# Low-rank product folded into rounded weights, and norms done tile by tile at the end of four layers

### What does this kernel compute?

```python
x = x + film_xattn(ln(x), ctx)   # A: top-k attention -> film, s4d convolution, gelu MLP, layernorm at the end
x = x + self_attn(ln(x))         # B: 16 heads, rotary, causal
x = x + qat_lora_ffn(ln(x))      # C: below
x = x + cross_attn(ln(x), ctx)   # D: 8 heads of 64 over 4096 context tokens
x = x + latent_attn(ln(x))       # E: selection, three branches
x = x + experts(x)               # F: 16 experts

def fake_quant_weight(w):
    scale = jnp.max(jnp.abs(w)) / 127
    return jnp.clip(jnp.round(w / scale), -128, 127) * scale
def qat_lora_linear(x, W, b, A, B):      # rank 16, SCALING = 2
    return x @ fake_quant_weight(W).T + b + SCALING * ((x @ A.T) @ B.T)
h = gelu(qat_lora_linear(x, W_fc, b_fc, A_fc, B_fc))          # 256 -> 1024
h = qat_lora_linear(h, W_proj, b_proj, A_proj, B_proj)        # 1024 -> 256
# end of A:   xt = xt + gelu(ln(xt)*g + b @ W1 + b1) @ W2 + b2;  return ln(xt) * g_out + b_out
```

### Which lines change?

The norm stages before B, C, D and E go. Each layer ahead of them now adds its residual tile by tile, and measures, normalises, turns and copies each tile while the next ones are computed. The root is taken as exp(-0.5 ln(var + eps)) per tile. The weights of the second feed-forward layer are loaded in the convolution stage; there too the low-rank product 2 * A.T B.T is computed for both matrices. VectorE rounds the weights during the film MLP and adds the low-rank product to them, so the second layer is a plain MLP. Self attention's weights are loaded during the film MLP, those of the latent layer at the start of selection.

```diff
 def convolution_stage(nc, m, a, kf, zf, fo, y, k_mlp, f, delta):
...
             def _(sp):
                 sp.dma_start(fb[:], a["c_fb"]...).then_inc(landed, 16)
+                ffn_loads(a, f, sp)
                 mlp_loads(a, k_mlp, sp)
             def _(pe):
+                pe.wait_ge(f.lora_landed, LORA_LOADS)
+                for c in range(DC + HC):
...
+                    ins = nc.tensor.transpose(ap_[:, c // 4 % 2, c % 4 * P:(c % 4 + 1) * P], src, m.ident[:])
...
+                for n in range(8):
...
+                    if n < 4:
+                        ins = nc.tensor.matmul(dp[:, n % 2, :], aT[:, n // 2, :], f.b1l[:, n % 2 * BANK:(n % 2 + 1) * BANK],
+                                               start=True, stop=True)
+                    else:
+                        for c in range(2):
+                            ins = nc.tensor.matmul(dp[:, n % 2, c * D:(c + 1) * D], aT[:, DC + 2 * (n - 4) + c, :],
+                                                   f.b2l[:], start=True, stop=True)
+                    ins.then_inc(d_ready, 1)
                 pe.wait_ge(landed, 16)
                 for h in range(H):
                     pe.wait_ge(z_ready, DC * (h + 1))
...
+def second_products(nc, pe, m, k, hT, yp, y_ready, y_done, r):
+    for t in range(NT):
+        if t >= 2:
+            pe.wait_ge(y_done, t - 1)
...
+        ins.then_inc(y_ready, 1)
+        if t >= LAG:                      # LAG = 2
+            turn_tile(nc, pe, m, r, t - LAG)
+    for t in range(NT - LAG, NT):
+        turn_tile(nc, pe, m, r, t)
+
+def measure_tile(nc, dve, n, t, src):
+    nc.vector.bn_stats(n.stats[:, t, :], src).then_inc(n.stats_done, 1)
+    dve.wait_ge(n.stats_done, t + 1)
+    nc.vector.bn_aggr(n.agg[:, t, :], n.stats[:, t, :]).then_inc(n.var_ready, 1)
+
+def root_tile(nc, act, n, t, eps):
+    act.wait_ge(n.var_ready, t + 1)
+    nc.scalar.activation(n.logs[:, t:t + 1], n.agg[:, t, 1:2], ACT.Ln, bias=eps).then_inc(n.log_done, 1)
+    act.wait_ge(n.log_done, t + 1)
+    nc.scalar.activation(n.rstd[:, t:t + 1], n.logs[:, t:t + 1], ACT.Exp, scale=-0.5).then_inc(n.rstd_ready, 1)
+
+def normalise_tile(nc, dve, m, r, n, t, src):
+    dve.wait_ge(n.rstd_ready, t + 1)
+    nc.vector.tensor_scalar(m.xn[:, t, :], src, n.agg[:, t, 0:1], n.rstd[:, t:t + 1],
+                            ALU.subtract, ALU.mult).then_inc(r.normed_ready, 1)
+
+def turn_tile(nc, pe, m, r, t):
+    pe.wait_ge(r.normed_ready, t + 1)
+    if t >= 2:
+        pe.wait_ge(r.copied, t - 1)
+    for c in range(DC):
+        ins = nc.tensor.transpose(r.turned[:, t % 2, c * P:(c + 1) * P], m.xn[:, t, c * P:(c + 1) * P], m.ident[:])
+    ins.then_inc(r.turned_ready, 1)
...
+def film_mlp_stage(nc, m, a, k, f, s, y, delta):
...
+            def _(act):
+                gelus(nc, act, k, hT, hp, h_ready, h_done)
+                act.wait_ge(step, 1)
+                for t in range(NT + LAG):
+                    if t < NT:
+                        root_tile(nc, act, out, t, eps[:, 0:1])
+                    if 1 <= t <= NT:
+                        root_tile(nc, act, b, t - 1, eps[:, 0:1])
+                    if t >= LAG:
+                        copy_tile(nc, act, m, to, t - LAG)
+            def _(dve):
...
+                for n in range(2):
+                    link(v.tensor_scalar(flat[n], flat[n], inv[:, n:n + 1], ROUND, ALU.mult, ALU.add))
+                    link(v.tensor_scalar(flat[n], flat[n], -ROUND, QMAX, ALU.add, ALU.min))
+                    link(v.tensor_scalar(flat[n], flat[n], -QMAX - 1.0, scale[:, n:n + 1], ALU.max, ALU.mult))
+                    link(v.tensor_tensor(flat[n], flat[n], delta[:, n, :], ALU.add))
+                for t in range(NT + LAG):
+                    if t < NT:
+                        dve.wait_ge(y_ready, t + 1)
+                        v.tensor_tensor(y[:, t, :], y[:, t, :], yp[:, t % 2, 0:D], ALU.add).then_inc(y_done, 1)
+                        dve.wait_ge(y_done, t + 1)
+                        measure_tile(nc, dve, out, t, y[:, t, :])
+                    if 1 <= t <= NT:
+                        dve.wait_ge(out.rstd_ready, t)
+                        v.scalar_tensor_tensor(out=y[:, t - 1, :], ..., in1=k.gain[:], ...)
+                        dve.wait_ge(gained, t)
+                        v.scalar_tensor_tensor(out=m.x[:, t - 1, :], ..., in1=m.x[:, t - 1, :], ...)
+                        dve.wait_ge(x_done, t)
+                        measure_tile(nc, dve, b, t - 1, m.x[:, t - 1, :])
+                    if t >= LAG:
+                        normalise_tile(nc, dve, m, to, b, t - LAG, m.x[:, t - LAG, :])
...
+def ffn_stage(nc, m, a, f):      # no loads, no rounding, no low-rank products
+            def _(pe):
+                first_products(nc, pe, m, f, hp, h_ready, h_done)
+                second_products(nc, pe, m, f, hT, yp, y_ready, y_done, to)
+            def _(dve):
+                for t in range(NT + 1):
+                    if t < NT:
+                        dve.wait_ge(y_ready, t + 1)
+                        v.tensor_tensor(m.x[:, t, :], m.x[:, t, :], yp[:, t % 2, 0:D], ALU.add).then_inc(y_done, 1)
+                        dve.wait_ge(y_done, t + 1)
+                        measure_tile(nc, dve, d, t, m.x[:, t, :])
+                    if t >= 1:
+                        normalise_tile(nc, dve, m, to, d, t - 1, m.x[:, t - 1, :])
...
 def rotary_attention_stage(nc, m, k):        # five of eight output tiles are made inside the loop, three after it
                 values(QUADS - 1)
+                for t in range(len(out_at)):
+                    turn_tile(nc, pe, m, to, t)
...
                     v_.tensor_tensor(x, x, src, ALU.add).then_inc(out_done, 1)
+                    dve.wait_ge(out_done, outs.index((b, t)) + 1)
+                    measure_tile(nc, dve, c_norm, b * TPB + t, x)
```

More of the change, by code:

```diff
@@ L84, in __call__, with __init__ @@
         self.eng.wait_ge(self.sem, self.n)
+class Parts:
+    def __init__(self, hold):
+        self.hold, self.at = hold, 0
+    def __call__(self, *dims, rows=P):
+        n = math.prod(dims)
+        flat = self.hold[0:rows, self.at:self.at + n]
+        self.at += n
+        names = [f"d{i}" for i in range(len(dims))]
+        return flat.rearrange(f"p ({' '.join(names)}) -> p {' '.join(names)}", **dict(zip(names, dims)))
 class Persistent:
@@ L91, in __init__ @@
         self.x = st.sb("x", [P, NT, D])
-        self.xnT = st.sb("xnT", [P, DC, N])
+        self.xnT, self.xn = st.sb("xnT", [P, DC, N]), st.sb("xn", [P, NT, D])
         self.ident = st.sb("ident", [P, P])
@@ L1171, in _ @@
                         ins.then_inc(b_ready, 1)
+            @block.scalar
+            def _(act):
+                for r in range(3):
+                    n = min(4, DC + HC - 4 * r)
+                    act.wait_ge(a_ready, r + 1)
+                    nc.scalar.copy(aT[:, 4 * r:4 * r + n, :], ap_[:, r % 2, 0:n * P].rearrange("r (c p) -> r c p", c=n)
+                                   ).then_inc(a_done, 1)
+                for n in range(8):
+                    act.wait_ge(d_ready, n + 1)
+                    nc.scalar.mul(delta[:, n // 4, n % 4 * BANK:(n % 4 + 1) * BANK], dp[:, n % 2, :],
+                                  LORA).then_inc(d_done, 1)
+                act.wait_ge(d_done, 8)
             @block.vector
@@ L1263, with __init__ @@
 class SelfKeep:
[L1266 to L1270, removed]
+    def __init__(self, st, hold):
+        part = Parts(hold)
+        self.wq, self.wk, self.wks = (part(DC, CC * P) for _ in range(3))
+        self.wv, self.wo = part(DC, D), part(2, D)
+        self.tabqc, self.tabs = part(2, T), part(T)
+        self.chunks = part(2, 4, P)
         self.qk_landed, self.v_landed, self.landed = st.sem("qk_landed"), st.sem("v_landed"), st.sem("landed")
@@ L1472, in _ @@
                     project_out(b, t, proj[:, n % 2, 0:D])
+                for t in range(len(out_at), NT):
+                    turn_tile(nc, pe, m, to, t)
             @block.vector
@@ L1528, in _ @@
                         combine(i - 1)
+                for t in range(len(out_at)):
+                    normalise_tile(nc, dve, m, to, c_norm, t, m.x[:, t, :])
                 combine(QUADS - 1)
@@ new lines, in _, with first_products @@
+                for t in range(len(out_at)):
+                    copy_tile(nc, act, m, to, t)
+                for t in range(len(out_at), NT):
+                    root_tile(nc, act, c_norm, t, eps[:, 0:1])
+                    if t > len(out_at):
+                        copy_tile(nc, act, m, to, t - 1)
+                copy_tile(nc, act, m, to, NT - 1)
+                act.wait_ge(to.copied, NT)
+LAG = 2
+def first_products(nc, pe, m, k, hp, h_ready, h_done):
+    HALVES = N // BANK
+    for f in range(HC):
+        for h in range(HALVES):
+            i = f * HALVES + h
+            if i >= 4:
+                pe.wait_ge(h_done, i - 3)
+            for c in range(DC):
```

(173 more changed lines are left out.)

240 lines of the change are left out of this document (90 added, 150 removed).

### What did one profiled run look like?

The page is one execution under the profiler, slowest core; times in us unless marked ns, Lnnn a source line. Parts: engine busy times, 40 slices in busy tenths (PEclk is TensorE's granted clock), DMA queues, the critical chain, the costliest instruction groups (busy, mean ns, idle before and its releaser), DMA issues. The chain is left out here.

```text
span 3030.7 us, 59768 instructions
## 1 busy us (share of the span) xinstructions
PE 2503.3 (83%) x24642; PEld 1681.2 (55%) x24642; DVE 1569.4 (52%) x3391; ACT 1051.2 (35%) x1300; POOL 862.2 (28%) x485
## 2 busy tenths in 40 slices
PE   6686877477668849689999999999995889998498
PEld 3354444233345624367666776677763567777266
DVE  3989898967424430254444444554434344454532
ACT  3565656424212111133443343433431123332111
POOL 0334333301001000045665655656561100000000
PEclk8677777686788979899999999999997799999599
DMA  3012111010101010300100100010002000000452
GB/s 113 1 32 66 59 44 42 1 47 1 39 4 37 2 31 0 78 1 2 43 2 2 31 13 2 1 43 1 1 1 86 0 2 3 3 3 3 168 209 98
DMA packets 63301, 99.70 MB, mean 33 GB/s; under 512 B 8055, under 2 KB 48778, under 8 KB 58684
## 3 DMA queue, kind: packets, MB, share of 16 engines
q1 hardware_dynamic: 62844, 95.76, 10.1%
q0 software_dynamic: 192, 0.13, 0.0%
HBM read 94.76 MB, written 1.05 MB: 32 GB/s over the span
## 5 line engine op out<-in xcount | busy, mean ns | idle before, releaser
L1850 POOL TENSOR_TENSOR ctx_total<-ctx_total,ctx_pT 128x1024 f32<-128x1024 f32 x240 | 564.6, 2353 | 354.1 <-ACT ctx_pT L2047 351.9
L2013 DVE TENSOR_REDUCE ctx_tops<-ctx_sc 128x1 f32<-128x512 f32 x512 | 329.2, 685 | 275.4 <-PE ctx_sc L1938 270.9
L2047 ACT ACTIVATE ctx_pT<-ctx_work 128x1024 f32<-128x1024 f32 x256 | 261.9, 1023 | 548.3 <-PE ctx_work L1897 543.8
L1869 PE MATMUL ctx_acc<-ctx_pT,ctx_v 128*64 128x256 f32 x2048 | 279.3, 394 | 1.2 <-DVE ctx_o_all L2001 1.1
L1897 PE MATMUL ctx_work<-ctx_qT,ctx_kT 64*128 64x256 f32 x2048 | 264.0, 376 | 3.2 <-issue 3.2
L495 DVE MAX8 topk_cand<-topk_s 128x8 f32<-128x128 f32 x1024 | 226.4, 278 | 28.8 <-ACT topk_s L679 28.1
L1897 PEld LDWEIGHTS ctx_work<-ctx_qT,ctx_kT 64*128 64x128 f32 x2048 | 196.2, 188 | 33.9
L1925 PEld LDWEIGHTS ctx_proj<-ctx_wv,ctx_ctxR 64*128 64x128 f32 x3072 | 191.1, 189 | 19.6 <-DVE ctx_v L2025 13.1
L1925 PE MATMUL ctx_proj<-ctx_wv,ctx_ctxR 64*128 64x128 f32 x3072 | 195.5, 274 | 7.0 <-DVE ctx_v L2025 4.8
L408 PE MATMUL topk_work<-topk_kT,topk_qT 32*128 32x512 f32 x512 | 198.8, 870 | 0.0
L1911 PE MATMUL ctx_proj<-ctx_ctxR,ctx_wk 64*128 64x256 f32 x1536 | 194.1, 386 | 3.8 <-ACT ctx_kTb L2053 2.9
(11 more groups left out here) (597 smaller groups left out, 4153.2 us busy)
## 6 DMA issues: line engine op xcount, KB each, us to landing
moe_w<-in_moe_w_dram SPq DMA_DIRECT2D x32, 1024.0 KB, 7.8
topk_ctxc<-in_ctxT_dram SPq DMA_DIRECT2D x64, 192.0 KB, 3.0
topk_ctx<-in_ctx_dram SPq DMA_DIRECT2D x4, 3072.0 KB, 13.6
ctx_ctxR<-in_ctxT_dram SPq DMA_DIRECT2D x64, 192.0 KB, 3.7
film_mlp_w<-in_L_xattn_W_dram SPq DMA_DIRECT2D x2, 1024.0 KB
branches_vw<-in_lat_ws_dram SPq DMA_DIRECT2D x1, 1536.0 KB, 6.6
branches_v<-in_lat_ww_dram SPq DMA_DIRECT2D x1, 1536.0 KB, 14.3
keep_x<-in_x_dram SPq DMA_DIRECT2D x1, 1024.0 KB, 5.2
```

Source lines behind the costliest of these rows:

```text
L1850: ins = nc.gpsimd.tensor_tensor(sums, sums, p, ALU.add)
L1869: ins = nc.tensor.matmul(acc[H2[e], 0:T], v[:, slot, g, e * CD:(e + 1) * CD], pT[:, s % PS, e, j, :], start=(g == 0), stop=(g == KT_N - 1))
L2013: nc.vector.tensor_reduce(tops[:, k, w // TPB:w // TPB + 1], sc[:, (2 * w + e) % 3, :], X, ALU.max).then_inc(max_free, 1)
L2047: nc.scalar.activation(pT[:, s % PS].rearrange("p e j t -> p e (j t)"), work[:], ACT.Exp).then_inc(p_ready, 1)
```

### How fast was the old version?

| | |
|---|---|
| median of 3 runs | 3035.11 us (3030.92 to 3035.32) |
| profiled execution | 3032.58 us, span 3030.7 us |
| TensorE / VectorE / ScalarE / GpSimd busy | 83% / 52% / 35% / 28% |
| convolution: first and last VectorE instruction | 777.7 to 804.5 us |
| film MLP: last product ends, last add ends | 886.7, 887.2 us |
| final norm, gain and bias, norm before self attention, up to its first product | 887.6 to 919.8 us |
| self attention's last residual add to the first weight load of the second layer | 1081.0 to 1094.9 us |
| the second layer's loads, peaks and rounding, up to the first product | 1094.9 to 1119.1 us |
| its rank-16 products of stage one, up to the first hidden product | 1119.1 to 1124.4 us |
| last add of context attention, first reading of `m.xnT` in selection | 2309.1, 2330.3 us |
| one bn_stats, one add, one normalise of a tile on VectorE | 0.43, 0.42, 0.41 us |

### What was predicted before the run?

Where the change acts, one engine works at a time, with the gaps all on the path. The terms -34 -32 -8 -11 +9 -3 +1 sum to -78 us, so 2957 us, range 2932 to 2980.

### Faster or slower?

New time over old: 0.977, so faster.

The changed kernel took 2962.64 us (median of four, 2954.5 to 2968.29) against 3034.73 us before (median of four too): ratio 0.977, 95% interval 0.9753 to 0.9788, some 70 us faster. The profiled execution is the slowest of the four, 2968.29 us with a span of 2966.1 us, so the spans of the two traces differ by only 64.6 us.

A forecast was written before the change was run, and what follows sets the result against it.

The forecast's parts named there:

- the hidden products: Second feed-forward layer: its 64 hidden products take 46.4 us against the first layer's 29.5 without 16-row products, minus 17 to 18.
- The context gap: Before the context queries: the 17.7 us gap falls to about 9.5, weights still loading at the stage's entry, minus 8.
- ln and exp would alternate without a table load: In the tiles' roots: ln and exp need no table loads of their own, as in top-k attention; no cost counted.
- its way to a slower kernel: Separate tables for ln and exp: 40 roots with two 1.28 us loads cost 102 us, ending at 3059 us; slower 0.04.
- The selection gap: Between context attention and selection: the 21 us gap falls by about 11.
- The film layer: TensorE waits some 3.4 us for each of six tiles, losing 20 of the 23 us won in the gap: minus 3.
- The convolution: Low-rank transposes and eight products on TensorE, waiting for small loads before the inverse transform: plus 9 us.
- The norm terms: Tile-by-tile norms: film layer minus 3 us, selection gap minus 11 us.
- the second layer's two stretches: Gap behind self attention, 43.4 us to about 9, minus 34; the second feed-forward layer itself, minus 32.

### Why was the prediction right, and where it was off?

**The main cause of the gain is that the second feed-forward layer reaches its products with its weights ready and with no low-rank products.** With the low-rank products put back into that layer, and all else of the change kept, the kernel took 2993.94 us, a ratio of 0.9868 to the kernel before on its chip against the change's 0.977: computing the low-rank product ahead and adding it to the weights (the fold) is worth 30 us net. With the norm stages of before put back and the early folded weights kept, the ratio was 0.9787 (0.9759 to 0.9814): nearly all of the 70 us stays. No run undid the early loading and rounding alone. It is worth some 24 us by estimate, from the 24.2 us that the loads, peaks and rounding took in the kernel before. From the end of self attention to the second layer's first hidden product the trace falls from 43.4 to 7.8 us, and that layer itself from 100.6 to 66.3 us. The prediction had -34 and -32 us for these two, the traces gave -35.6 and -34.3. Of its terms the hidden products, forecast at 17 to 18 us where its own rows differ by 16.9, gave 16.7.

**The context gap**, between the second layer's last add and the context queries, was forecast at -8 us, since the query weights still load at the stage's entry: -9.3 us measured, with 4.70 us of wait for that load left.

**The step that failed: ln and exp would alternate without a table load.** The prediction read this from top-k attention. That stage has a line of its own that loads a table with both functions at its start; the new code has none, and in the changed kernel every one of its 40 roots loads twice, 80 loads of 1283 ns, 102.6 us of ScalarE. The prediction had named just this as its way to a slower kernel, and priced it with all loads on the path. That price was wrong too: with one explicit table load per layer the ratio fell only from 0.977 to 0.9724, 14 us. With TensorE's stall in the film layer taken away as well (below) the same loads were worth 39 us (0.9754 to 0.9624). The Trainium skill, in "ScalarE: Activation LUTs", section "Table sets: the hidden batching unit", says that ln followed by exp costs one load, as one set holds both. The trace agrees only where that set is asked for: no reload between the roots in the kernel with the explicit loads, two per root in the changed kernel. The same page's section "What ACT_TABLE_LOAD costs" gives about 1283 ns for the load, as measured here, and about 2.66 us with the drain for a switch of set; here the load begins 0.03 us behind the ln (869.93 plus 0.29 us, then 870.25) and the exp within 0.02 us of the load's end (870.25 plus 1.28 us, then 871.54), so that the measured price of a switch in this loop is 1.3 us.

**The selection gap**, between context attention and the selection of the latent layer, was forecast at -11 us and came to nothing (61.1 to 61.0 us from the first output add to the latent layer's product). The gap behind the last add did shrink, by 8.7 us (21.2 to 12.5), but two loads, ln, exp and copy take ScalarE 3.38 us a tile where the adds had come every 1.73 us, so the output tiles grew by 8.5 us. With the table loaded once the stretch took 49.3 us: the 11 us were there.

**The film layer**, forecast at -3 us (23 us won in the gap behind it, 20 lost to a wait of TensorE ahead of each turned tile), lost 7.8 us. The gap behind its last add fell by 21.6 us (32.7 to 11.1), but up to that add the layer grew by 29.3 us (65.0 to 94.3). The stall was sized well (3.4 us forecast, 3.06 measured, for each of six tiles). What was missing is the price behind it: the granted clock of TensorE over these tiles was 0.76 of full speed where it was 1.00 in the kernel before, and the 16 products after a stall took 5.4 to 6.0 us instead of 3.72, 9.6 us more over five tiles. With the table loaded once and the stall left in, the products stayed at 5.4 to 6.0 us; with the turn put one tile later and the table loads left in, all eight groups took 3.72 us. So the slow products come with the stall and not with the loads. The turn alone shortened this stretch by 16 us in the trace, to 89.1, while the medians show 5 us, which is within the noise. No run settles this difference. With both edits the stretch took 72.6 us instead of 105.4, at a granted clock of 0.95.

**The convolution**, which now computes the low-rank product, was forecast at +9 us and cost 13.3. The mechanism was right: without the low-rank steps the stretch fell by 13.9 us. The prediction gave its 9 us in one piece, so which part was too small cannot be said. Measured were a start 5.9 us into the stage, when the small loads had landed, 2.3 us of transposes and eight products, one every 1.7 us, at a granted clock of 0.50. A product of the same shape took 1.12 us between full products (17.9 us for 16, with the fold undone), so by estimate the clock accounts for some 5 us. No run took the clock away.

**The sum** came out at 2962.64 us against a forecast of 2957, and that it came so near is in part luck. In the traces the change won 64.6 us and not 78. The norm terms were forecast 22 us too good and the convolution 4, while the second layer's two stretches and the context gap gave 5 us more than forecast, and 8 us came from stretches that the change hardly touches (start of the kernel and the body of context attention). No run isolates those.

### What carries over to other kernels?

A stage that shows two functions without a table load between them proves it for that stage only: look for what loaded the table there, and for every new pair of functions count the table loads in the new trace. When a tail is spread over the tiles of a loop, write down for each tile in which step of the other engine its input is finished; here a turn that came one step too early stalled TensorE once a tile, and the stall was paid a second time in slower products. Two such losses can hide each other, as the stall and the table loads did (14 and 5 us alone, 44 us together), so take them out together before judging either.

### What had not been expected of the hardware

With a stall of 3.06 us in each tile of 9.5 to 10.8 us TensorE's granted clock was 0.76 over the last 70 us of the film layer, and the groups of 16 products took 5.4 to 6.0 us. That lies between the 3.72 us of full clock and twice as much, an estimate for half clock from single products that take 592 ns or up to 1192 ns, so the clock changed inside the groups. With the turn one tile later, stalls of at most 1.79 us in tiles of 6.5 us left it at 1.00 (869 to 901 us of that trace), with 3.72 us for each group.

The low-rank stretch of the convolution (783.0 to 797.1 us) stood at 0.50, the level of 1.2 GHz, although TensorE was busy through all of it with products of 16 rows, while the output tiles of the film layer in the kernel before stood at 1.00, the level of 2.4 GHz. The Trainium skill, in "TensorE: Matmul & The Clock Gate", section "What's actually happening", names two states of the clock, 1.2 and 2.4 GHz; the trace agrees, as these two stretches stand at just these levels.
